# State-space layer: Exp and the mix with the state product in two halves of four heads

### What is the reference?

```python
A_cs = jnp.cumsum(Ac, axis=-1)
L = jnp.exp(segsum(Ac))                  # decay between two tokens, per head, 0 above the diagonal
M = jnp.einsum('bcihn,bcjhn->bcijh', Ch, Bh) * jnp.transpose(L, (0, 2, 3, 4, 1))
Y_diag = jnp.einsum('bcijh,bcjhp->bcihp', M, hc)
...
y = (Y_diag + Y_off).reshape(b, S, H_M, P_M)[:, :s] + D_res
yg = y * jax.nn.silu(gate)
...                                      # norm per group
out = jnp.einsum('bsd,od->bso', y, out_proj_w)
return residual + out
```

### What was edited?

Exp and the multiply are each issued as two instructions of four heads (512 elements a partition) where there was one of eight heads. The semaphores `s_exp` and `s_mix` count halves. VectorE waits for each half of Exp, and TensorE waits for the first half of the multiply before the first head and for the second half before the fifth.

```diff
--- before.py
+++ after.py
@@ -1672,12 +1672,14 @@
 
                 def heads(g, hf, b):
                     m = (2 * g + hf) * B + b
-                    pe.wait_ge(s_mix, m + 1)
+                    pe.wait_ge(s_mix, 2 * m + 1)
                     pe.wait_ge(s_hdt, m + 1)
                     if b < 2:
                         pe.wait_ge(s_wlo, g * NW + at[("o", hf * FH + FH - 1)] + 1)
                     pe.wait_ge(s_yadd, m - 1 if b else (2 * g + hf) * B)
                     for j in range(HB):
+                        if j == HB // 2:
+                            pe.wait_ge(s_mix, 2 * m + 2)
                         rows = slice(j % 2 * PH, (j % 2 + 1) * PH)
                         last = nc.tensor.matmul(ps_w[b % 2][rows, j // 2 * P:(j // 2 + 1) * P], hid[:, b, j * PH:(j + 1) * PH],
                                                 mix[b % 2][:, j, :], start=True, stop=True)
@@ -1848,7 +1850,9 @@
 
                 def exponentials(m, b):
                     act.wait_ge(s_neg, m + 1)
-                    nc.scalar.activation(mix[b % 2][:], mix[b % 2][:], ACT.Exp, scale=-1.0).then_inc(s_exp, 1)
+                    for r in range(2):
+                        heads_of = mix[b % 2][:, 4 * r:4 * r + 4, :]
+                        nc.scalar.activation(heads_of, heads_of, ACT.Exp, scale=-1.0).then_inc(s_exp, 1)
 
                 def take_gated(m, b):
                     act.wait_ge(s_yg, m + 1)
@@ -1975,7 +1979,7 @@
 
                 def mask_products(g, half):
                     dve.wait_ge(s_cb, 2 * g + half + 1)
-                    dve.wait_ge(s_mix, 2 * g * B)
+                    dve.wait_ge(s_mix, 4 * g * B)
                     nc.vector.tensor_tensor(cb[:, half * BH:(half + 1) * BH, :], ps_t[:], over(through[:], 1, BH),
                                             ALU.mult).then_inc(s_cbm, 1)
 
@@ -2028,10 +2032,12 @@
                         nc.vector.tensor_copy(skip_of[rows, :], pairs[rows, :, i]).then_inc(s_skip, 1)
 
                 def mixing(g, m, b):
-                    dve.wait_ge(s_exp, m + 1)
                     if b == 0:
                         dve.wait_ge(s_cbm, 2 * g + 2)
-                    nc.vector.tensor_tensor(mix[b % 2][:], mix[b % 2][:], over(cb[:, b, :], 1, HB), ALU.mult).then_inc(s_mix, 1)
+                    for r in range(2):
+                        heads_of = mix[b % 2][:, 4 * r:4 * r + 4, :]
+                        dve.wait_ge(s_exp, 2 * m + r + 1)
+                        nc.vector.tensor_tensor(heads_of, heads_of, over(cb[:, b, :], 1, 4), ALU.mult).then_inc(s_mix, 1)
 
                 def split_gated(m, b):
                     dve.wait_ge(s_yhi, m + 1)
```

### What did one profiled run look like?

The page is one execution under the profiler, slowest core; times in us unless marked ns, Lnnn a source line. Parts: engine busy times, 40 slices in busy tenths (PEclk is TensorE's granted clock), DMA queues, the critical chain, the costliest instruction groups (busy, mean ns, idle before and its releaser), DMA issues. The chain is left out here.

```text
span 3659.3 us, 59512 instructions
## 1 busy us (share of the span) xinstructions
PE 3294.4 (90%) x20076; PEld 2768.1 (76%) x20076; DVE 2468.8 (67%) x4192; ACT 1915.9 (52%) x4044; POOL 762.5 (21%) x804
## 2 busy tenths in 40 slices
PE   5799999989999999999969999996599799999995
PEld 4677777777777777778758888885477688888884
DVE  5567667666677667676667777776666566666665
ACT  4465656656566565666634444442166444444441
POOL 3111121111212112121123333322111022222221
PEclk8899999999999999999989999998799799999997
DMA  2211101011110111110120110100100001100101
GB/s 66 61 38 37 39 27 39 27 43 32 38 33 24 41 38 38 32 33 30 29 82 30 31 40 30 31 28 7 47 1 0 31 30 32 44 31 30 36 6 44
DMA packets 112305, 124.01 MB, mean 34 GB/s; under 512 B 10261, under 2 KB 68010, under 8 KB 111994
## 3 DMA queue, kind: packets, MB, share of 16 engines
q1 hardware_dynamic: 111994, 120.04, 10.6%
HBM read 113.72 MB, written 6.29 MB: 33 GB/s over the span
## 5 line engine op out<-in xcount | busy, mean ns | idle before, releaser
L1972 DVE SCALAR_TENSOR_TENSOR mb_conv<-mb_padded,mb_conv_w,mb_conv 128x512 f32<-128x512 f32 x480 | 373.6, 779 | 175.4 <-ACT mb_conv L1811 134.5
L1543 POOL TENSOR_TENSOR mb_squares<-mb_squares 128x256 f32<-128x256 f32 x128 | 115.3, 901 | 1286.9 <-ACT mb_squares L1860 1286.9
L210 PE MATMUL mb_ps_x<-mb_h_hi,mb_wx_hi 128*128 128x512 f32 x640 | 281.2, 439 | 46.1 <-DVE mb_wx_lo L1960 45.0
L210 PE MATMUL mb_ps_x<-mb_h_hi,mb_wg_hi 128*128 128x256 f32 x1024 | 300.1, 293 | 4.2 <-ACT mb_gate L1841 4.2
L212 PE MATMUL mb_ps_x<-mb_h_hi,mb_wg_lo 128*128 128x256 f32 x1024 | 287.7, 281 | 0.0
L211 PE MATMUL mb_ps_x<-mb_h_lo,mb_wg_hi 128*128 128x256 f32 x1024 | 287.6, 281 | 0.0
L212 PE MATMUL mb_ps_x<-mb_h_hi,mb_wx_lo 128*128 128x512 f32 x640 | 267.5, 418 | 0.0
L211 PE MATMUL mb_ps_x<-mb_h_lo,mb_wx_hi 128*128 128x512 f32 x640 | 266.0, 416 | 0.0
L757 ACT ACTIVATE xa_probs<-xa_masked,xa_negmax 128x128 f32<-128x128 f32 x512 | 199.5, 391 | 115.7 <-DVE xa_negmax L878 115.7
L750 ACT ACTIVATE xa_o_hi<-xa_ps_o 128x512 fp32r<-128x512 f32 x128 | 76.6, 598 | 332.9 <-PE xa_ps_o L212 332.9
L1847 ACT ACTIVATE mb_mix<-mb_ps_s 128x1024 f32<-128x1024 f32 x128 | 131.3, 1026 | 170.5 <-PE mb_ps_s L1660 170.5
(11 more groups left out here) (372 smaller groups left out, 9430.2 us busy)
## 6 DMA issues: line engine op xcount, KB each, us to landing
mb_raw_x<-L_attn_in_proj_w SPq DMA_DIRECT2D x80, 256.0 KB, 2.7
mb_raw_g<-L_attn_in_proj_w SPq DMA_DIRECT2D x64, 256.0 KB, 2.8
mb_raw_o<-L_attn_out_proj_w SPq DMA_DIRECT2D x64, 256.0 KB, 3.1
xa_raw_a<-L_xattn_wq SPq DMA_DIRECT2D x8, 1024.0 KB
xa_raw_a<-L_xattn_wo SPq DMA_DIRECT2D x8, 1024.0 KB, 5.1
xa_raw_a<-L_xattn_Wq SPq DMA_DIRECT2D x8, 1024.0 KB
xa_raw_a<-L_xattn_Wo SPq DMA_DIRECT2D x8, 1024.0 KB, 5.3
mb_segment<-mb_sum_rows SPq DMA_DIRECT2D x256, 8.0 KB
```

Of the source, the lines that this page charges most:

```text
L210: nc.tensor.matmul(dst, a_hi, b_hi, start=first, stop=False)
L1543: nc.gpsimd.tensor_tensor(squares[:, 0:2, :], squares[:, 0:2, :], squares[:, 2:4, :], ALU.add).then_inc(s_pair, 1)
L1972: nc.vector.scalar_tensor_tensor(out=conv[:, part, :], in0=padded[:, part, j:j + P], scalar=taps[j], in1=conv[:, part, :], op0=ALU.mult, o ...
```

### How long did it take before?

| what | before |
|---|---|
| median of 3 runs | 3662.36 us (3662.18 to 3663.77) |
| profiled execution, its own time | 3661.21 us |
| span of the profile | 3659.3 us |
| mean granted TensorE clock | 0.956 of full speed |
| TensorE matmul busy | 3294.4 us, 90% of the span |
| VectorE busy | 2468.8 us, 67% |
| ScalarE busy | 1915.9 us, 52% |
| products of the heads (L1682) | 2048 matmul instructions, from 153.6 to 1849.6 us |
| Exp (L1851) | 128 instructions of 128x1024, median 1060 ns |
| multiply with the state product (L2034) | 128 instructions of 128x1024, median 1224 ns |

### Did it help?

Run time stayed within half a per cent, down by 0.49%.

| what | before | after |
|---|---|---|
| median, 5 runs each | 3662.18 us (3658.63 to 3663.77) | 3642.04 us (3640.02 to 3647.89) |
| profiled execution, its own time | 3661.21 us | 3640.02 us |
| span of the profile | 3659.3 us | 3638.2 us |
| first to last products of the heads | 153.6 to 1849.6 us: 1696.0 us | 156.3 to 1827.6 us: 1671.3 us |
| mean granted TensorE clock, profiled execution | 0.956 | 0.952 |

The ratio after to before is 0.9951, 95% interval 0.9936 to 0.9965: about 18 us faster, 13 to 23. Of the 21.1 us between the spans the state-space layer's sequences give 24.7; the layer's first products come 2.7 us later, and the rest of the program takes 0.9 us longer.

The account below looks back on a forecast made before the run. The prediction took the kernel to be bound by TensorE, its end set by where TensorE stands still. It summed 3662 - 14 - 3 + 4 + 5 = 3654 us, between 3642 and 3668 us.

Parts of the forecast that it names:

- TensorE idles at the first sequence: Before the heads' products, first sequence of each half group: products end 0.9 us earlier, 14 us gained in all.
- At the second sequence 3 us more: TensorE's idle time of 0.21 us at each half group's second sequence may go too, gaining 3 us in all.
- A wait more costs TensorE 0.04 us at 112 sequences, 4 us: At the middle sequences, TensorE's extra wait costs 0.04 us x 112 = 4 us, with nothing to gain there.
- 0.08 us more VectorE time in each multiply lengthens the waits for the weight split, 5 us: Near the end of a half group, about 0.08 us more per multiply shows in TensorE's split waits, costing 5 us.
- The strongest way to a slower kernel: the stop breaks TensorE's queue: Stop amid heads' products: 13 us; VectorE's extra 0.08 us: 10 us; ends at 3671 us; slower by over 0.2%: chance 0.17.

### Why the prediction had the direction right and the costs wrong

The main cause of the measured gain, some 20 us, has two parts, and each was shown alone. With halves only at the first sequence of each half group the kernel took 3653.35 us against 3660.57 (ratio 0.9976). With halves at all other sequences it took 3648.88 us (0.9975). The first part is TensorE's idle time before the heads' products. The second is VectorE: its subtract for the low part of the gated output (`mb_yT_lo`) was held up behind GpSimd's add in seven of eight sequences, and with the change in four. By the ratios the parts are equal; in the traces the stretch from the first to the last products of the heads is 7.3 and 14.0 us shorter.

- **TensorE idles at the first sequence, and 16 x 0.9 = 14 us go.** The mechanism was right: in the trace the products start 0.96 us sooner, and TensorE's waits for the multiply fell from 19.2 to 0.3 us. Alone this was worth 9 us (5 to 12). In that kernel the granted clock fell to 0.50 in six stretches near the end of a half group, where it was 1.00 before; at 1.4 us each that is about the missing time. Over the whole stretch of the heads' products TensorE waited 16.0 us less in that kernel, but the same matmuls were busy 7.0 us longer.
- **At the second sequence 3 us more.** That failed. The 0.21 us of idle time there went, but the next wait, for ScalarE's gate, grew from 0.26 to 0.54 us; by the third sequence the lead was 0.96 us again.
- **A wait more costs TensorE 0.04 us at 112 sequences, 4 us.** That failed, and no row had given the 0.04 us: the eight heads' products take 1.09 us with the stop as without it, and their start lies where it lay in the sequences that had no idle time.
- **0.08 us more VectorE time in each multiply lengthens the waits for the weight split, 5 us.** This is the step that failed most. The multiply did grow, from 1.22 to 1.29 us. But the waits for the split fell from 43.9 to 38.5 us, since a subtract a little further on, of the same 128x512 elements in both kernels, went from 1.23 to 0.68 us in three of the eight sequences: its total busy time fell from 148.5 to 122.5 us. The wait follows the subtract: with halves only at the first sequence the subtract stayed at 148.4 us and the wait at 45.9 us, and with GpSimd's add held back it was 38.6 us. The trace before had the sign of it: two elementwise instructions of VectorE with the same shape, 0.69 and 1.23 us. The prediction looked at the multiply alone, and never asked who held the subtract.
- **What tipped it.** In the sixth sequence two halves of Exp take 1.16 us where one took 1.07, so ScalarE's square behind them, and with it GpSimd's add, came 0.1 us later, while VectorE's subtract came when it always had. The add thereby fell behind the subtract instead of ahead of it. That chain is read from the rows. What was tested is its last link: with whole Exp and multiply and only GpSimd's add held until the subtract was done, all 128 subtracts took 0.68 us and the kernel 3647.69 us against 3660.57 (ratio 0.9964).
- **The strongest way to a slower kernel: the stop breaks TensorE's queue.** It did not come about: 1.09 us for the products either way.

The forecast of 3654 us thus lay some 12 us above the measured 3642: costs of 4 and 5 us that were not paid and a gain of about 9 us on VectorE that was not seen, against 3 us and some 5 us of early gain that were counted and not won. That the measured time still lies at the lower end of the range of 3642 to 3668 us is in part luck: about half of the gain came from a cause that the prediction did not have, and its misses partly cancel. The separate wait for each half adds about 7 us inside the layer: with one wait for all eight heads the stretch of the products took 1678.7 and 1678.6 us in two traces, with the change 1671.3 and 1672.1. In the time of the whole kernel, 3644.10 us beside 3639.93, the intervals overlap.

### What carries over to other kernels?

When an elementwise instruction of VectorE takes much longer than another of its shape, ask what GpSimd runs beside it before taking the duration as its cost; one semaphore wait on the idle engine was worth 13 us here, against 18 to 20 us of the whole change. Cutting a step in two paid here where the next engine stood idle for it, 16 of 128 times; elsewhere it only moved the order in which two engines met, by a tenth of a microsecond, and that counted as much. Check a wait that goes away against the next one behind it, and against the granted clock.

### What did the runs show of the hardware?

VectorE's subtract of two SBUF tiles took 0.68 us alone and 1.23 us when GpSimd's add had begun as little as 0.05 us ahead; when the two began within 0.02 us of each other, the add took longer in its place (1.26 us in the sixth sequence, 0.74 us before). A stop on a semaphore between short matmuls cost nothing that can be seen when its semaphore had already been reached (16 instructions in 1.09 us with it and without). Two instructions of 512 elements took 0.09 to 0.10 us longer than one of 1024 on ScalarE (1.15 or 1.16 against 1.06) and 0.07 us longer on VectorE (1.29 against 1.22). After idle times of 1.15 and 1.16 us the granted clock was 1.00 in one kernel and 0.50 in another, so the length of that last idle time alone does not tell which level follows; what else told it was not tried.
